# Two MoE layers in a transformer kernel: expert rows added in memory by the scatter, in place of a fetch and two additions on chip

### Which function is being tuned?

```python
def _L0_ffn_ref(x, router_w, w1_w, w1_b, w2_w, w2_b, wg_w, wg_b):
    B, S, D, F, E, K = (4, 256, 128, 512, 8, 2)
    probs = softmax(einsum('bsd,ed->bse', x, router_w))
    token_probs, probs_idx = top_k(probs, K)
    gates_e = ...                       # token_probs, at the chosen experts, else 0
    def body(acc, params):              # over the 8 experts
        y = gelu(einsum('bsd,fd->bsf', x, wgw) + wgb)
        h = y * (einsum('bsd,fd->bsf', x, w1w) + w1b)
        out = einsum('bsf,df->bsd', h, w2w) + w2b
        return acc + out * g[..., None]
...
x = x + attn_a(layernorm(x))
x = x + ffn(layernorm(x))
x = x + attn_b(layernorm(x))
x = x + ffn(layernorm(x))
```

### Which lines change?

The table now begins as a copy of x: during attention, SyncE stores each finished pair of tiles of x to it. Both rows of a token are added to the token's one row by the scatter itself (compute_op=ALU.add). Each tile's scatters wait until those of the tile before have landed. The fetch and both additions are gone. After stage f, x is loaded back from the table in three parts, and the statistics are taken part by part; after stage g, the table is copied to the output, from memory to memory, in four parts. The loops of GpSimd over tiles and of SyncE over pairs are unrolled, and token_rows gives both choices of a token the same row.

```diff
+                def save(b):
+                    sp.wait_ge(a.x, b + 1)
+                    sp.dma_start(x_tiles[:, QT * b:QT * b + QT, :], x[:, QT * b:QT * b + QT, :]
+                                 ).then_inc(follows[t].saved, 16)
+                for b in range(NB + 3):
+                    if live(b):
+                        rows(b, b % SPAN)
+                    if t in follows and live(b - 3):
+                        save(b - 3)
...
-                for ring in range(CHUNKS):
-                    fetch(ring, ring)
-                with sp.Fori(1, NT // CHUNK // CHUNKS) as i:
-                    for ring in range(CHUNKS):
-                        sp.wait_ge(e.x, CHUNKS * i - CHUNKS + ring + 1)
-                        fetch(CHUNKS * i + ring, ring)
+                for c in range(PARTS) if following else ():
+                    part = tiles_of_part(c, PARTS)
+                    sp.dma_start(x[:, part, :], x_tiles[:, part, :]).then_inc(e.fetched[c], 16)
...
+            sp.wait_ge(done(stages[-1]), DONE[stages[-1]])
             for c in range(STORES):
+                rows = slice(c * TOKENS // STORES, (c + 1) * TOKENS // STORES)
                 if stages[-1] in moes:
-                    sp.wait_ge(moes[stages[-1]].x, NT // CHUNK * (c + 1) // STORES)
+                    sp.dma_start(out.rearrange("b s d -> (b s) d")[rows].rearrange("(r k) d -> r (k d)", r=P),
+                                 x_by_token[rows].rearrange("(r k) d -> r (k d)", r=P)).then_inc(s_out, 16)
...
+                pool.wait_ge(e.saved, 16 * NB)
+
                 def store(i, par):
                     pool.wait_ge(e.y, i + 1 + RING)
                     pool.tensor_tensor(y[:, par], y[:, par], y_prob[:, par].unsqueeze(2).to_broadcast([P, ST, D]),
                                        ALU.mult).then_inc(e.scaled, 1)
                     pool.wait_ge(e.scaled, i + 1)
                     pool.sem_inc(e.turns, 1)
+                    if i:
+                        pool.wait_ge(e.stored[(i - 1) % RING], 16 * ST * ((i - 1) // RING + 1))
                     for s_ in range(ST):
                         pool.indirect_dma_start(
-                            out=y_by_token, in_=y[:, par, s_, :], in_offset=None,
+                            out=x_by_token, in_=y[:, par, s_, :], in_offset=None,
                             out_offset=bass.IndirectOffsetOnAxis(ap=y_row[:, par, s_:s_ + 1], axis=0),
-                        ).then_inc(e.stored[par], 16)
-                with pool.Fori(0, SLOT_TILES // RING) as m_:
-                    for par in range(RING):
-                        store(RING * m_ + par, par)
-
-                def combine(i, ring):
-
-                    pool.wait_ge(e.fetched[ring], 16 * TOP * (i + 1))
-                    pool.tensor_tensor(y_in[:, ring, 0], y_in[:, ring, 0], y_in[:, ring, 1], ALU.add
-                                       ).then_inc(e.scaled, 1)
...
+                            compute_op=ALU.add).then_inc(e.stored[par], 16)
+                for i in range(SLOT_TILES):
+                    store(i, i % RING)
...
-                def combine(k, ring):
-                    dve.wait_ge(e.scaled, SLOT_TILES + k + 1)
-                    tiles = bass.ds(CHUNK * k, CHUNK)
-                    nc.vector.tensor_tensor(x[:, tiles, :], x[:, tiles, :], y_in[:, ring, 0], ALU.add
-                                            ).then_inc(e.x, 1)
...
+                if t == stages[-1]:
+                    for par in range(RING):
+                        dve.wait_ge(e.stored[par], 16 * ST * (SLOT_TILES // RING))
+                for c in range(PARTS) if t != stages[-1] else ():
+                    load_stats(e.fetched[c], c)
```

More of the change, by code:

```diff
@@ L55 @@
 ST = SLOTS // P
-CHUNK = 4
-CHUNKS = 4
 PARTS = 3
@@ L174, in __init__ @@
         self.y = m.sem(f"{tag}_y")
-        self.x = m.sem(f"{tag}_x")
+        self.saved = m.sem(f"{tag}_saved")
         self.scattered = [m.sem(f"{tag}_scattered{i}") for i in range(2)]
@@ L178, in __init__ @@
         self.stored = [m.sem(f"{tag}_stored{i}") for i in range(RING)]
-        self.fetched = [m.sem(f"{tag}_fetched{i}") for i in range(CHUNKS)]
+        self.fetched = [m.sem(f"{tag}_fetched{i}") for i in range(PARTS)]
 def build(nc, ins, out, stages=("a", "f", "b", "g")):
@@ L335, in build @@
         y_prob = sb("y_prob", [P, RING, ST])
-        y_in = w[:].rearrange("p r c -> p (r c)")[:, 0:CHUNKS * TOP * CHUNK * D].rearrange(
-            "p (r c j d) -> p r c j d", r=CHUNKS, c=TOP, j=CHUNK)
         x_by_slot = nc.dram_tensor("x_by_slot", [E * REGION, X_COLS], F32, kind="Internal").ap()
-        y_by_token = nc.dram_tensor("y_by_token", [TOP * TOKENS + E * SLOTS, D], F32, kind="Internal").ap()
+        x_by_token = nc.dram_tensor("x_by_token", [TOP * TOKENS + E * SLOTS, D], F32, kind="Internal").ap()
+        x_tiles = x_by_token[0:TOKENS].rearrange("(t p) d -> p t d", p=P)
         ps_scores = [ctx.enter_context(nc.psum_tensor(f"ps_scores{i}", [P, 3, 512], F32)) for i in range(2)]
@@ L446, in rows @@
                                      negmaxT[j * width:(j + 1) * width, :].bitcast(F32)).then_inc(a.negmax_rows, 16)
-                with sp.Fori(0, NB // SPAN) as i:
-                    for k in range(SPAN):
-                        rows(SPAN * i + k, k)
+                def save(b):
[7 more added lines that the diff above has]
+                        save(b - 3)
             def moe(t, following):
@@ L495, in _ @@
                     moe(t, stages[k + 1] if k + 1 < len(stages) else None)
+            sp.wait_ge(done(stages[-1]), DONE[stages[-1]])
             for c in range(STORES):
+                rows = slice(c * TOKENS // STORES, (c + 1) * TOKENS // STORES)
                 if stages[-1] in moes:
-                    sp.wait_ge(moes[stages[-1]].x, NT // CHUNK * (c + 1) // STORES)
-                else:
-                    sp.wait_ge(done(stages[-1]), DONE[stages[-1]])
-                part = tiles_of_part(c, STORES)
-                sp.dma_start(out_dram[:, part, :], x[:, part, :]).then_inc(s_out, 16)
+                    sp.dma_start(out.rearrange("b s d -> (b s) d")[rows].rearrange("(r k) d -> r (k d)", r=P),
+                                 x_by_token[rows].rearrange("(r k) d -> r (k d)", r=P)).then_inc(s_out, 16)
+                else:
+                    part = tiles_of_part(c, STORES)
+                    sp.dma_start(out_dram[:, part, :], x[:, part, :]).then_inc(s_out, 16)
             sp.wait_ge(s_out, 16 * STORES)
@@ L589, in store @@
                     pool.sem_inc(e.turns, 1)
+                    if i:
+                        pool.wait_ge(e.stored[(i - 1) % RING], 16 * ST * ((i - 1) // RING + 1))
                     for s_ in range(ST):
                         pool.indirect_dma_start(
-                            out=y_by_token, in_=y[:, par, s_, :], in_offset=None,
+                            out=x_by_token, in_=y[:, par, s_, :], in_offset=None,
                             out_offset=bass.IndirectOffsetOnAxis(ap=y_row[:, par, s_:s_ + 1], axis=0),
-                        ).then_inc(e.stored[par], 16)
-                with pool.Fori(0, SLOT_TILES // RING) as m_:
-                    for par in range(RING):
-                        store(RING * m_ + par, par)
-                def combine(i, ring):
-                    pool.wait_ge(e.fetched[ring], 16 * TOP * (i + 1))
-                    pool.tensor_tensor(y_in[:, ring, 0], y_in[:, ring, 0], y_in[:, ring, 1], ALU.add
-                                       ).then_inc(e.scaled, 1)
-                with pool.Fori(0, NT // CHUNK // CHUNKS) as i:
-                    for ring in range(CHUNKS):
-                        combine(i, ring)
+                            compute_op=ALU.add).then_inc(e.stored[par], 16)
+                for i in range(SLOT_TILES):
+                    store(i, i % RING)
             for t in stages:
@@ L781, in _, with load_stats @@
         def _(dve):
-            def load_stats(c):
-                dve.wait_ge(s_x_in[c], 16)
+            def load_stats(loaded, c):
+                dve.wait_ge(loaded, 16)
                 for t in range(NT)[tiles_of_part(c, PARTS)]:
@@ L788, in _ @@
             for c in range(PARTS - 1):
-                load_stats(c)
+                load_stats(s_x_in[c], c)
             dve.wait_ge(s_const, 16 * 3)
@@ L797, in _ @@
             nc.vector.memset(zero_col[:], 0.0).then_inc(s_dve_const, 1)
-            load_stats(PARTS - 1).then_inc(s_dve_const, 1)
+            load_stats(s_x_in[PARTS - 1], PARTS - 1).then_inc(s_dve_const, 1)
             dve.wait_ge(s_dve_const, 2)
@@ L1133, in stage_rows @@
                     nc.vector.tensor_copy(slot_now[:, par], slot_f[:])
-                    nc.vector.tensor_copy(rows[:, par, :, :, X_ROW].bitcast(U32), token_rows[:, bass.ds(2 * r, QT), :])
+                    nc.vector.tensor_copy(rows[:, par, :, :, X_ROW].bitcast(U32),
```

(1 more changed line is left out.)

### Where does the old version spend its time?

How to read it: one execution, slowest core, us unless ns; L and a number is a source line. 1 busy time by engine, 2 the same in 40 slices (tenths; PEclk the granted TensorE clock), 3 DMA queues, 4 the chain that set the end, 5 groups by cost and what they waited for, 6 DMA issues and landing times.

```text
span 2312.5 us, 53958 instructions
## 1 busy us (share of the span) xinstructions
PE 1880.2 (81%) x18888; PEld 1413.1 (61%) x18888; DVE 1645.8 (71%) x4757; ACT 1165.2 (50%) x2094; POOL 823.5 (36%) x863
## 2 busy tenths in 40 slices
PE   2888888888883899999268888888888829999990
PEld 1455555555552899999234544555554419999990
DVE  4467778787866677777645677777777667777773
ACT  1455555565542566666125555555555515666650
POOL 0002222232224466666500122222222345666564
PEclk9799999999975999999659999999999959999995
DMA  3000000000001666666500000000000035666757
GB/s 102 2 3 12 17 17 17 17 17 18 17 16 48 225 232 232 231 229 229 169 1 4 5 15 17 17 18 17 14 15 17 17 115 201 229 232 231 231 199 224
DMA packets 127733, 212.07 MB, mean 92 GB/s; under 512 B 16457, under 2 KB 97995, under 8 KB 127179
## 3 DMA queue, kind: packets, MB, share of 16 engines
q1 hardware_dynamic: 109898, 172.74, 23.0%
q0 software_dynamic: 17408, 35.95, 4.6%
q10 hardware_dynamic: 256, 1.07, 0.2%
HBM read 167.49 MB, written 42.24 MB: 91 GB/s over the span
## 4 chain that ended last, share of the span: by engine, by line
PE 37%; issue 23%; POOL 15%; DVE 15%; ACT 6%; DMA 2%; POOLq 0%; SPq 0%; DVEq 0%; ACTq 0%
POOL y_by_token L591 10%; PE ps_scores L1380 6%; DVE negmax L1001 5%; PE ps_scores L1371 4%; PE ps_o L1449 4%; POOL probs L586 4%; PE ps_scores L1416 4%; ACT probs L667 3%; PE ps_scores L1424 3%; DVE negmax L1003 3%; PE ps_scores L1384 2%; PE ps_work L1332 2%; PE ps_o L1452 2%; PE ps_scores L1472 2%; PE ps_work L1310 2%
## 5 line engine op out<-in xcount | busy, mean ns | idle before, releaser
L591 POOL DMA_INDIRECT y_by_token<-probs,y_row x288 | 338.6, 1176 | 164.6 <-POOL probs L586 117.2
L1001 DVE TENSOR_REDUCE negmax<-ps_scores 128x4 f32<-128x512 f32 x256 | 177.0, 691 | 303.8 <-PE ps_scores L1424 302.6
L667 ACT ACTIVATE probs<-ps_scores 128x1536 f32<-128x1536 f32 x256 | 372.1, 1453 | 28.7 <-PE ps_scores L1428 28.7
L631 ACT ACTIVATE gelu<-ps_scores,w 128x256 f32<-128x256 f32 x576 | 241.6, 470 | 247.0 <-PE ps_scores L1217 247.0
L885 DVE SCALAR_TENSOR_TENSOR probs<-ps_scores,w,gelu 128x256 f32<-128x256 f32 x576 | 252.3, 480 | 155.5 <-ACT gelu L631 155.4
L1215 PE MATMUL ps_scores<-moe_hi 128*128 128x256 f32 x1152 | 350.7, 304 | 4.0 <-DVE moe_lo L908 4.0
L548 POOL DMA_INDIRECT x_by_slot<-rows,slot_now x256 | 257.3, 1005 | 270.9 <-DVE rows L1138 203.2
L1217 PE MATMUL ps_scores<-moe_hi,moe_lo 128*128 128x256 f32 x1152 | 326.5, 283 | 0.0
L1216 PE MATMUL ps_scores<-moe_lo,moe_hi 128*128 128x256 f32 x1152 | 326.3, 283 | 0.0
L1003 DVE TENSOR_REDUCE negmax<-ps_scores 128x4 f32<-128x1024 f32 x256 | 310.7, 1214 | 0.0
L1226 PE MATMUL ps_scores<-w,probs 128*128 128x128 f32 x2304 | 304.6, 275 | 2.1 <-DVE probs L885 2.0
(11 more groups left out here) (213 smaller groups left out, 4427.3 us busy)
## 6 DMA issues: line engine op xcount, KB each, us to landing
w<-in_experts SPq DMA_DIRECT2D x144, 836.0 KB, 4.3
x_slots<-x_by_slot SPq DMA_DIRECT2D x144, 130.0 KB, 4.3
w<-y_by_token SPq DMA_DIRECT2D x64, 256.0 KB, 3.6
y_by_token<-probs,y_row POOLq DMA_INDIRECT x288, 3.4
qk_stack<-negmaxT SPq DMA_DIRECT2D x256, 8.0 KB
x_by_slot<-rows,slot_now POOLq DMA_INDIRECT x256, 2.4
out<-x SPq DMA_DIRECT2D x4, 1024.0 KB, 9.6
x_by_slot<-in_no_rows ACTq DMA_DIRECT2D x8, 130.0 KB, 3.4
```

Source lines behind the costliest of these rows:

```text
L591: pool.indirect_dma_start(out=y_by_token, in_=y[:, par, s_, :], in_offset=None, out_offset=bass.IndirectOffsetOnAxis(ap=y_row[:, par, s_:s ...
L667: nc.scalar.activation(probs[:, u % 2, :], scores, ACT.Exp).then_inc(a.exp, 1)
L1001: nc.vector.tensor_reduce(negmax[:, 0, u ^ 1, :], ps[:, 0, :].rearrange("p (j k) -> p j k", j=G), AX.X, ALU.max, negate=True).then_inc(a.m ...
```

### How long did it take before?

| | |
|---|---|
| time, median of 3 runs | 2311.43 us (2311.3 to 2318.93) |
| the profiled execution: its time, and its span | 2314.31 us, 2312.5 us |
| granted TensorE clock, mean | 0.923 |
| TensorE matmuls busy | 1880.2 us (81%) |
| VectorE busy | 1645.8 us (71%) |
| ScalarE busy | 1165.2 us (50%) |
| GpSimd busy | 823.5 us (36%) |
| moved by transfers | 212.07 MB, 92 GB/s over the span |

### Did it help?

Change in run time: +7.6%.

The changed kernel takes 2486.39 us (median of 4 runs, 2484.28 to 2494.79) against 2313.51 us for the kernel before beside it: a ratio of 1.076, 95% interval 1.0728 to 1.0793. The profiled execution has a span of 2485.6 us, 173.1 us more than before. The forecast of slower holds; its 2378 us falls 108 us short of the time measured, though that lies within the range.

What follows compares the result with a forecast made beforehand. The prediction took GpSimd's serial scatter loop to set the MoE pace, about 5.6 us per tile for 4.86: 107 us lost over 144 tiles, less 41 us from the tails, 66 us slower. It predicted 2378 us, range 2268 to 2500 us.

Steps and rivals of the forecast that it cites:

- The forecast of slower: Whole kernel: slower by over 0.5%, chance 0.67; 66 us slower in sum, at 2378 us.
- the tails: After the two MoE layers: part-wise reload and statistics gain 16 us, the memory-to-memory copy 25 us.
- the loop that would set the pace: GpSimd in both MoE stages: dispatch, first scatter and gap, second scatter to landing; about 5.6 us per tile for 4.86.
- 5.0 us for this loop before any addition: GpSimd's loop per tile: about 0.3 us dispatch, 1.30 us first scatter and gap, 3.4 us second scatter to landing.
- the price of an adding scatter: GpSimd's loop per tile: fetching old rows from memory adds an estimated 0.6 us, net of relief to the queues.
- the bound of 1.7 us: Upper limit set for the addition's cost in GpSimd's loop, estimated at 0.6 us; the lower limit was nothing.
- the loop of 5.6 us: GpSimd's path per tile in the MoE stages: 5.0 us plus 0.6 us for the addition, against 4.86 us.
- 231 against 107: Both MoE stages: 107 us was the forecast loss of the loops over 144 tiles, at 5.6 us for 4.86.
- relief from a slower pace: Transfer queues in the MoE stages: slower tiles ease them, already netted into the addition's estimated 0.6 us.
- The way to the other side: MoE loops: with landing at 2.9 us, addition included, the loop fits 4.86 us, tails alone count: 2270 us; faster, chance 0.26.

### Why the prediction had the direction and missed the size

**The main cause.** The time went up because the wait and the addition come together. The wait puts issue, gap, and the landing of the neighbour into one serial loop per tile, and the adding scatter makes that loop 6.43 us in the mean of stage f where TensorE needs 4.85 us. Taken apart, neither costs much: adding scatters without the wait gave 2270 us, the wait with plain scatters 2259 us, neither of them 2256 us, both 2486 us, and the kernel before 2314 us. Each alone only just fits TensorE's pace, with mean steps of 4.94 us (adding, stages f and g) and 4.89 to 4.90 us (waiting). The two MoE loops lost 113 and 118 us, and the tails behind them gave back 20 and 33 us.

**Right: the loop that would set the pace.** The prediction laid the new path out as wake and dispatch, first scatter and gap, second scatter to landing, and held it against TensorE's 4.86 us. The chain of waits after the change consists of just these pieces: 0.27, 1.58, 0.30 and 4.2 us. Its 5.0 us for this loop before any addition was close as well: with the wait kept and plain scatters the second MoE stage took 4.89 us per tile, with the scatters' loop on the chain.

**Wrong: the price of an adding scatter.** The prediction put the addition at 0.6 us per tile. In the second MoE stage, under the same weight loads, the waiting loop took 6.49 us with the addition and 4.89 us without: 1.6 us, within the bound of 1.7 us that the prediction set but far from its estimate. It carried the first scatter and its gap over from plain scatters, at 1.30 us. With the addition the first scatter's issue takes 1.58 us, not 1.00, and that term is 1.88 us: 0.58 of the 0.83 us by which the loop of 5.6 us was too short. The prediction looked for the price only in the landing, as a fetch of old rows from memory, and put 3.4 + 0.6 = 4.0 us there; 4.17 to 4.35 us were seen in mid-stage. That holds the longer issue of the second scatter too. No count here shows the fetch: GpSimd's queue moved 35.95 MB with the addition and without.

In quiet queues at the end of a stage, where the two kinds can be compared best, the waiting loop is 3.81 us with plain scatters and 5.4 us with adding ones. Of that 1.6 us difference, 1.2 us are the two issues (0.96 to 1.01 us against 1.56 to 1.58) and only 0.4 us come after them. So most of an addition's price was on GpSimd, not in memory. Over 144 tiles the 0.83 us make 120 of the 124 us by which the two loops lost more than forecast (231 against 107). The tails gained 12 us more than forecast and the attention stages 5, which leaves the shortfall of 108 us.

**Part of it: the queues.** The prediction netted the price against relief from a slower pace. With both wait and addition kept but the weight loads cut to 136 of 1,672 columns, the kernel took 2404 us and the loop 5.9 us: the weights are worth some 80 us of the 2486, and the loop stays over TensorE's pace without them.

**Right, but too small: the tails.** Predicted were 16 and 25 us of gain, measured 20 and 33 us. The second tail is 15.2 us and not 23: the copy from memory to memory was faster than the estimate.

**The way to the other side.** The prediction held that with a landing of 2.9 us the loop would fit TensorE's 4.86 us, addition and all. That sum, too, took the first scatter for a plain one. With its 1.88 us and 0.27 us of dispatch the landing would have to stay below 2.7 us, and an adding scatter took 3.2 to 3.4 us even in quiet queues. The 2270 us that it named for that case is near what the kernels took whose loops kept TensorE's pace, 2256 to 2270 us.

**Beside the price of a scatter.** The Trainium skill, DMA: Bandwidth & Descriptors, section "Anatomy of one DMA — SWDGE (gpsimd) path", fits a transfer issued by GpSimd as 2.0 us and its bytes over 436 GB/s, and calls descriptor generation small and variable; an estimate by it is 2.15 us for the 64 KB of one scatter. The plain scatter agrees (2.23 us in quiet queues, issue included). The adding one does not, with about 3.3 us, and the measurement decides. The same page of the Trainium skill, "Rules for kernel authors", says that an accumulating transfer beside another access of the same bytes can lose data, and to wait for the earlier one's semaphore. That is why the two rows of a token cannot simply be let go; no run here shows a lost addition.

The -10.5 and +5.3 us in the two attention stages stay unexplained; they are within what executions of the kernel before differ by. The five kernels with the copies of x and the unrolled loops all reach their first expert scatter somewhat earlier than the 770.8 us of before, at 755.8 to 765.7 us; whether that is the change or chance was not tried.

### What carries over to other kernels?

A wait that orders one transfer behind another turns its whole latency, from the start of the issue to the landing, into the floor of a loop; lay that loop out piece by piece and hold it against the pace of the bottleneck engine, here 4.86 us. When a transfer's kind changes, none of its rows may be carried over, its issue time on the engine least of all. Test wait and work apart, and look at how much room each leaves: here each alone was nearly free because it just fitted the pace of TensorE, and together they cost 231 us of loop.

### What did the runs show of the hardware that was not expected?

- An indirect scatter of 128 rows of 512 bytes takes GpSimd 1.56 to 1.58 us to issue when it adds and 0.96 to 1.01 us when it writes. The software queue's packets went from 17,408 to 49,664 over the program, which is 112 more for each of the 288 scatters.
- A scatter that GpSimd starts while VectorE's subtraction on 128x1024 weights (1.21 to 1.23 us) is running takes longer by the rest of that subtraction, less 0.07 to 0.13 us: in mid-stage 1.37 us against 0.96 plain and 2.12 against 1.56 adding. This held for 640 scatters of the six traces. In the changed kernel it met the second scatter of 121 of the 144 tiles and lengthened it by some 0.55 us each time.
- Adding scatters let run without waits raised the transfers' busy share in mid-stage from 0.69 to 0.85 (900 to 1085 us), at an unchanged 230 GB/s, and TensorE stayed busy throughout that stretch.
